# Folding the attention projection weights in eight pieces inside the first layer norm, evacuated by ScalarE

**Trace summary.** How to read it: one execution, slowest core, us unless ns; L and a number is a source line. 1 busy time by engine, 2 the same in 40 slices (tenths; PEclk the granted TensorE clock), 3 DMA queues, 4 the chain that set the end, 5 groups by cost and what they waited for, 6 DMA issues and landing times.

```text
span 2179.6 us, 67607 instructions
## 1 busy us (share of the span) xinstructions
PE 1913.8 (88%) x19065; PEld 1653.8 (76%) x19065; DVE 1409.2 (65%) x6352; ACT 1357.3 (62%) x4709; POOL 1413.3 (65%) x2164
## 2 busy tenths in 40 slices
PE   4898869999999999999878878777999999999985
PEld 3777757777777777777656666666999999999974
DVE  5777677777777777777754545453666666666655
ACT  3545457888888888888845555553555555555531
POOL 6777407777777777777746767775565565566554
PEclk8999969999999999999998999998999999999999
DMA  8899699960000000000021111111222222222248
GB/s 185 171 179 174 153 423 418 422 229 3 0 0 0 0 0 0 0 0 0 0 68 46 50 48 51 50 52 49 68 68 68 67 69 68 68 68 68 68 159 307
DMA packets 159491, 213.42 MB, mean 98 GB/s; under 512 B 28400, under 2 KB 128556, under 8 KB 149804
## 3 DMA queue, kind: packets, MB, share of 16 engines
q1 hardware_dynamic: 140166, 172.54, 27.0%
q0 software_dynamic: 18944, 38.60, 5.4%
q10 hardware_dynamic: 320, 1.54, 0.3%
HBM read 91.62 MB, written 120.98 MB: 98 GB/s over the span
## 4 chain that ended last, share of the span: by engine, by line
PE 57%; DVE 26%; issue 6%; DMA 4%; ACT 3%; POOL 2%; DVEq 1%; SPq 0%; POOLq 0%; ACTq 0%
PE bank L1660 13%; PE bank L1679 12%; PE bank L581 5%; DVE work L1109 5%; DVE region L1109 4%; PE bank L877 4%; PE bank L866 4%; DVE region L1123 3%; PE bank L1361 3%; PE bank L813 3%; PE bank L1371 3%; DMA xT<-routed_rows 2%; PE bank L803 2%; PE bank L859 2%; ACT xT L1411 2%
## 5 line engine op out<-in xcount | busy, mean ns | idle before, releaser
L1739 POOL DMA_INDIRECT routed_rows<-xT x300 | 349.8, 1166 | 246.3 <-DVE xT L1726 156.3
L1689 ACT ACTIVATE xT<-bank,xT 128x128 f32<-128x128 f32 x1200 | 343.2, 369 | 256.6 <-PE bank L1660 255.8
L1702 DVE COPY xT<-region 128x1028 f32 x302 | 213.8, 708 | 222.2 <-issue 203.1
L1606 POOL DMA_INDIRECT slot_rows<-xT,work x284 | 275.8, 971 | 124.0 <-issue 81.3
L1660 PE MATMUL bank<-xT 128*128 128x128 f32 x2408 | 333.2, 282 | 0.0
L1679 PE MATMUL bank<-xT 128*128 128x128 f32 x2400 | 317.8, 275 | 0.0
L1660 PEld LDWEIGHTS bank<-xT 128*128 128x128 f32 x2408 | 293.4, 192 | 9.6
L1679 PEld LDWEIGHTS bank<-xT 128*128 128x128 f32 x2400 | 293.0, 192 | 0.0
L974 POOL TENSOR_SCALAR work<-work 128x128 f32<-128x128 f32 x512 | 180.8, 381 | 82.9 <-DVE work L1115 82.9
L974 POOL TENSOR_SCALAR region<-region,work 128x128 f32<-128x128 f32 x512 | 181.0, 383 | 78.1 <-DVE work L1115 78.1
L534 POOL COPY work<-region 32x1792 f32<-32x1792 f32 x48 | 167.5, 3490 | 65.7 <-DMA region<-in_x_dram 50.7
(11 more groups left out here) (265 smaller groups left out, 4239.7 us busy)
## 6 DMA issues: line engine op xcount, KB each, us to landing
slot_rows<-region SPq DMA_DIRECT2D x73, 1040.0 KB, 22.3
region<-in_x_dram SPq DMA_DIRECT2D x192, 196.0 KB
xT<-slot_rows SPq DMA_DIRECT2D x302, 65.0 KB
xT<-routed_rows SPq DMA_DIRECT2D x17, 1024.0 KB, 7.8
region<-in_L_ffn_re_w_dram SPq DMA_DIRECT2D x32, 256.0 KB, 5.7
routed_rows<-xT POOLq DMA_INDIRECT x300
slot_rows<-xT,work POOLq DMA_INDIRECT x284, 2.3
out_dram<-xT SPq DMA_DIRECT2D x17, 256.0 KB, 5.3
```

What stands on the lines that cost most here:

```text
L1606: nc.gpsimd.indirect_dma_start(slot_rows, bass.IndirectOffsetOnAxis(ap=send_to[q][:, j, k:k + 1], axis=0), send[q][:, j, k, :], None).then ...
L1689: nc.scalar.activation(act_r[u % 2][:, k, :], bank[2 + u % 2][:, k * 128:(k + 1) * 128], ACT.Gelu, bias=tile_w[u % 3][:, 2 * HIDDEN + k:2 ...
L1702: nc.vector.tensor_copy(tile_w[c % 3].unsqueeze(1), expert_w[:, bass.ds(e, 1), :]).then_inc(w_ready, 1)
L1739: nc.gpsimd.indirect_dma_start(routed_rows, bass.IndirectOffsetOnAxis(ap=y_to[u], axis=0), y_row[u], None).then_inc(y_sent[u], 16)
```

**Old kernel.**

| what | value |
|---|---|
| time, median of 3 | 2185.34 us (2180.52 to 2185.78) |
| profiled execution: its own time / its span | 2181.41 us / 2179.6 us |
| busy share of the span: PE, DVE, ACT, POOL | 88%, 65%, 62%, 65% |
| first instruction of the folding on TensorE (bias transposes) | 256.43 us |
| first `turn` of the norm on TensorE | 263.85 us |
| last `put` of the norm ends | 312.79 us |
| from one `back` to the next, mean of 14 (273.46 to 308.86 us) | 2.53 us |
| granted TensorE clock, 262 to 266 us / 274 to 282 us | 1.00 / 0.50 |
| VectorE busy, ScalarE busy, 274 to 282 us | 7.07 us, 4.44 us |
| filling of `slot_rows` by DMA, issued after the folding | 73 transfers, 1040 KB each |

**Reference program.**

```python
h = concat([tok_embed(x), tree_positions(x_txt)], axis=1)          # 64 images x 142 rows x 128
h = h + attn(layernorm(h), Wl, bl, Wq, Wk, Wv, Wo, bo)
h = h + moe_ffn(layernorm(h), gate_w, re_w1, ...)

def attn(x, Wl, bl, Wq, Wk, Wv, Wo, bo):                           # 16 heads of 32
    xh = einsum('bsi,hoi->bhso', x, Wl) + bl[None, :, None, :]
    Q = einsum('bhsi,hid->bhsd', xh, Wq)                           # K and V likewise
    ...
    return cat @ Wo.T + bo
```

**Modification.** The folding leaves its place ahead of the norm and is cut into eight pieces: bias transposes; four times four heads; the transposes of `Wo`; the folded biases; the output bias. Piece n is computed by TensorE at the end of group n of the norm and evacuated by ScalarE at group n + 1, between the square root and the `put`. The pieces use banks 4 and 5 in turn, so `turn` runs two groups ahead (banks 0 to 3) in place of three. VectorE has none of the folding left.

```diff
+        FOLD_PIECES = QUADS + 4
+        def fold_bank(n):
+            return bank[4 + n % 2]
-        def fold_pe(pe):
+        def fold_pe(pe, n):
+            into = fold_bank(n)
+            if n >= 2:
+                pe.wait_ge(fold_ev, n - 1)
+            if n == 0:
+                pe.wait_ge(attnw_in, 160)
+                pe.wait_ge(ffnb_in, 80)
...
+            elif n <= QUADS:
                 for k in range(QH):
-                    last = nc.tensor.matmul(bank[j][:, k * 96:(k + 1) * 96], wl_sb[:, 4 * j + k, :],
-                                            wqkv_sb[:, 4 * j + k, :, :], start=True, stop=True)
+                    h = QH * (n - 1) + k
+                    last = nc.tensor.matmul(into[:, k * 96:(k + 1) * 96], wl_sb[:, h, :], wqkv_sb[:, h, :, :], start=True, stop=True)
...
             last.then_inc(fold_mm, 1)
+        def fold_act(act, n):
+            got = fold_bank(n)
+            act.wait_ge(fold_mm, n + 1)
+            if n == 0:
+                nc.scalar.copy(blT, got[:, 0:16])
+                nc.scalar.copy(gate_wT[:, :], got[:, 16:32])
+                last = nc.scalar.copy(b1T[:, :], got[:, 32:104])
+            elif n <= QUADS:
+                q = QH * (n - 1)
+                last = nc.scalar.copy(qkv_w[:, :, q:q + QH, :], got[:, 0:QH * 96].rearrange("p (h c d) -> p c h d", h=QH, c=3))
...
+            last.then_inc(fold_ev, 1)
-        def fold_dve(dve):
...
-        TURN_AHEAD = 3
+        TURN_AHEAD = 2
...
                 back(g)
                 if g + TURN_AHEAD < NGROUPS:
                     turn(g + TURN_AHEAD)
+                if g < FOLD_PIECES:
+                    fold_pe(pe, g)
...
                 nc.scalar.activation(sd_n[:, g % 2, 0:n], meanvar_n[:, g % 2, 0:n, 1], ACT.Sqrt, bias=eps_col[:, :]).then_inc(n1_sd, 1)
+                if 0 < g <= FOLD_PIECES:
+                    fold_act(act, g - 1)
                 if g:
                     put(g - 1)
                 act.wait_ge(n1_scaled, g + 1)
...
         def weights_sp(sp):
             sp.wait_ge(piece_mm, RING + PIECES * TURNS_1)
-            sp.wait_ge(fold_mm, QUADS + 3)
+            sp.wait_ge(fold_mm, FOLD_PIECES)
             fill_sp(sp)
...
-            fold_dve(dve)
             dve.wait_ge(cls_done, 1)
             norm1_dve(dve)
...
             pe.wait_ge(cls_done, 1)
-            fold_pe(pe)
-            pe.wait_ge(fold_ev, FOLD_EV)
             norm1_pe(pe)
```

More of the change, by code:

```diff
@@ L208, in setup_pe @@
             nc.tensor.transpose(bank[7][:, 66:67], poly_row[:, :], ident[0:1, 0:1]).then_inc(setup_mm, 1)
-        def fold_pe(pe):
[L211 to L217, removed]
-                for k in range(QH):
-                    last = nc.tensor.matmul(bank[j][:, k * 96:(k + 1) * 96], wl_sb[:, 4 * j + k, :],
-                                            wqkv_sb[:, 4 * j + k, :, :], start=True, stop=True)
-                last.then_inc(fold_mm, 1)
-            for k in range(QUADS):
-                last = nc.tensor.transpose(bank[4][:, k * 128:(k + 1) * 128], wo_sb[:, k * 128:(k + 1) * 128], ident[:, :])
-            last.then_inc(fold_mm, 1)
[L225 to L238, removed]
@@ new lines, in build @@
+        FOLD_PIECES = QUADS + 4
[8 more added lines that the diff above has]
+                pe.wait_ge(ffnb_in, 80)
+                nc.tensor.transpose(into[:, 0:16], bl_raw, ident[0:HEADS, 0:HEADS])
+                nc.tensor.transpose(into[:, 16:32], gate_raw, ident[0:EXPERTS, 0:EXPERTS])
+                last = nc.tensor.transpose(into[:, 32:104], b1_raw, ident[0:ALL_EXPERTS * FB, 0:ALL_EXPERTS * FB])
+            elif n <= QUADS:
+                for k in range(QH):
+                    h = QH * (n - 1) + k
+                    last = nc.tensor.matmul(into[:, k * 96:(k + 1) * 96], wl_sb[:, h, :], wqkv_sb[:, h, :, :], start=True, stop=True)
+            elif n == QUADS + 1:
+                for k in range(QUADS):
+                    last = nc.tensor.transpose(into[:, k * 128:(k + 1) * 128], wo_sb[:, k * 128:(k + 1) * 128], ident[:, :])
+            elif n == QUADS + 2:
+                for c in range(3):
+                    for h in range(HEADS):
+                        g, q = divmod(h, QH)
+                        if c == 2:
+                            g, q = q, g
+                        last = nc.tensor.matmul(into[32 * q:32 * q + 32, c * QUADS + g:c * QUADS + g + 1],
+                                                wqkv_sb[:, h, c, :], blT[:, h:h + 1], start=True, stop=True)
+            else:
+                pe.wait_ge(fold_ev, n)
+                for k in range(QUADS):
+                    last = nc.tensor.matmul(into[:, 0:1], woT[:, k, :], qkv_b[:, 2 * QUADS + k:2 * QUADS + k + 1],
+                                            start=(k == 0), stop=(k == QUADS - 1))
+            last.then_inc(fold_mm, 1)
@@ new lines, in fold_act @@
+        def fold_act(act, n):
[8 more added lines that the diff above has]
+                last = nc.scalar.copy(qkv_w[:, :, q:q + QH, :], got[:, 0:QH * 96].rearrange("p (h c d) -> p c h d", h=QH, c=3))
+            elif n == QUADS + 1:
+                last = nc.scalar.copy(woT[:, :, :], got[:, :].rearrange("p (k d) -> p k d", k=QUADS))
+            elif n == QUADS + 2:
+                last = nc.scalar.copy(qkv_b[:, :], got[:, 0:3 * QUADS])
+            else:
+                last = nc.scalar.activation(out_b[:, :], got[:, 0:1], ACT.Identity, bias=bo_col[:, :])
+            last.then_inc(fold_ev, 1)
@@ L277, in setup_dve @@
             nc.vector.tensor_copy(posc[:, :], bank[7][:, 65:67]).then_inc(setup_ev, 1)
-        def fold_dve(dve):
[L280 to L293, removed]
         SETUP_EV = W_BANKS + 2
-        FOLD_EV = QUADS + 3
+        FOLD_EV = QUADS + 4
         tok_i = sb("tok_i", [IMAGES, TEXT], I32)
```

**After the run.** Run time went up by 1.0%.

The changed kernel takes 2208.91 us (median of 3, 2207.1 to 2212.2) against 2185.34 us before. The ratio is 1.0102 with a 95% interval of 1.0074 to 1.0130: slower by about 1%.

What follows compares the result with a forecast made beforehand. Only the first norm and the folding ahead of it run where the change acts, so each microsecond there moves the end: -7.4 + 12 + 22 = +26.6 us, perhaps 1 to 2 less; predicted 2210 us, range 2197 to 2218.

Steps and rivals of the forecast that it cites:

- The folding's own stretch: Ahead of the first norm: the change takes away the folding's stretch, 256.43 to 263.85 us, a saving of 7.4 us.
- With `turn` two groups ahead: About 8 norm groups without a piece: VectorE's stats wait for `turn`, about 4.1 us a group, +12 us in all.
- With a piece: Eight norm groups: ScalarE meets the piece's evacuation ahead of `put`; 42 us against 20, so +22 us.
- its lower end: Norm at full granted clock: transposes and pieces halve, the loss is about 13 us; this sets the range's 2197 us.
- The late fill by DMA: The fill starts some 38 us later, but its reader waits for the end of attention; nothing counted.
- The other side: Pieces and copies fit TensorE's and ScalarE's idle time, lead of two suffices, 7.4 us kept: 2178 us; faster given 4%.
- the first argument: The case for 2178 us: pieces and copies fit in 1.02 us of TensorE and ScalarE idle time before each `put`.
- 26.6 us in all: Whole kernel: -7.4 + 12 + 22 = +26.6 us, perhaps 1 to 2 less from the shorter start and small pieces.
- The second wait: ScalarE's wait for the piece ahead of `put` in the eight groups with a piece, put at +22 us.

**Why the prediction was right.**

The main cause of the measured outcome, 2208.91 us against 2185.34, is that the change put two new waits into the loop of the first layer norm, which the kernel passes 18 times with nothing else to do. VectorE waits for the transposes ahead of its statistics (`turn`), which now run only two groups ahead, and ScalarE waits for each piece of the weight folding before it copies the norm's own result (`put`). With both waits taken out again, and the pieces left inside the norm's groups, the stretch from the end of the tree to the end of the norm ("the stage") fell by 30.2 us, from 80.32 to 50.07 us (57.49 before). That kernel took 2177.96 us beside 2188.5 for the kernel before in the same set of runs, 0.45% less (ratio 0.9955, 0.9933 to 0.9976). Some 6 of the 30.2 us, by an estimate from TensorE's times at half clock, are there only because TensorE was then granted nearly full clock during the pieces.

- *The folding's own stretch of 7.4 us is saved.* Right. From the tree's last write to the first transposition back (`back`) it was 13.47 us before and 6.06 after.
- *With `turn` two groups ahead VectorE waits for it in each group, and a group takes 4.1 us in place of 2.53.* Right, to the size. Of the nine intervals without a piece six took 4.06 to 4.10 us, one 4.42, and the last two 3.59 and 2.47. Over the nine it is +12.2 us, where +12 was said. With this lead alone changed in the kernel before, 14 of 17 intervals took 4.06 or 4.07 us and the kernel 2211.14 us beside 2188.5, so this wait by itself makes a loss as large as the whole change's (ratio 1.0111, 1.0078 to 1.0145).
- *With a piece, ScalarE takes the piece's copy ahead of `put`, while TensorE computes the piece only behind `back` and `turn`: 5.5 us for four heads.* Right in mechanism: 5.39 us at half clock, with ScalarE idle for 3.53 us. The sum was too large: +22 us was said, +18.0 measured. This term was mis-sized because it had the half clock for all pieces, and so 42 us for the eight intervals, which took 37.94. Two of the four with heads ran wholly or mostly at full clock, in 3.73 and 4.01 us in place of 5.5, and that is most of the difference. The other four took 4.23, 4.69, 5.51 and 5.00 where about 5 each was said. At half clock a piece of heads added 1.66 us to the chain against 1.5 estimated, and its copy took 0.48 us against 0.6; the two errors nearly cancel. The prediction had named the full clock, as what would set its lower end.
- *The late fill by DMA costs nothing.* It started some 37 us later, at about 301 us. The kernel with only the lead shortened began it at the old time and was no faster than the changed one. With the lead restored alone the fill also began at about 301 us, and the program outside the stage took 2119.6 us, the shortest of all six profiled executions. So no run shows a cost of it.
- *The other side: pieces and copies fit into idle time, 2178 us.* As argued, the order of the instructions forbade it, and the lead of two didn't suffice. With both mended (lead of three, each piece copied one group later) the kernel took 2177.96 us. But the idle time that the first argument counts on was there for TensorE at nearly full clock only: at half clock it needs 3.59 us for `back`, `turn` and a piece of heads, and a group lasts 2.53.
- *26.6 us in all, 2210 us.* The stage gave +22.8 us. The median moved by 23.6 us, inside the range of 2197 to 2218. That the forecast lies within 1.1 us of the measured 2208.91 is partly luck. The second wait was 4 us too large in it, only 1 to 2 us were taken off, and two medians of the kernel before differ by 3 us (2185.34 and 2188.5).

The two waits don't add up. The lead restored alone takes 12.4 us off the stage (to 67.88 us), the copy one group later alone takes 6.3 us off (to 74.05 us), both together 30.2 us. In a group with a piece they lie side by side, and the longer one sets the interval: eight such intervals took 37.94 us with both waits, 37.41 with only ScalarE's, 31.71 with only VectorE's, and 19.69 with neither. Taking one of them out of such a group therefore saves at most the difference to the other. The clock adds to the surplus: the 19.69 us were run mostly at full clock, the 31.71 mostly at half.

What stays open: the parts of the program that no kernel here changes differed by up to 7 us between the profiled executions (2119.6 to 2126.8 us outside the stage), and 4.7 us of the 27.5 us between the two spans lie there. They follow no edit. Nor did any run hold the clock at one level, so the share of the clock in the fastest kernel's gain is an estimate.

**What to carry to other kernels.**

Before a job is put into "idle time" of a pipelined loop, write the loop as a ring of who waits for whom in program order: an evacuation placed in front of the loop's own work must find its input already computed, which taking it one turn later gave here without a cost that the traces show. Then sum what each engine has to do in one turn, at both levels of the clock: the job is free only where that stays below the turn. Banks taken from the lead of a loop are paid for in every turn, also those without the extra job: here 1.5 us a group for one stage of lead. The Trainium skill (Perfetto Trace Analysis, section "Optimization Strategy") names both sides: interleaving regimes may help, and a gap that repeats steadily on the engine that should be saturated can mean too few buffers. The traces agree with both, with 0.45% gained once the order and the lead were right, and 1.87 us before VectorE's stats in each group of the norm when a stage of lead was missing.

**What the runs showed of the hardware.**

TensorE's granted clock was 0.50 (1.2 GHz) in the norm of the kernel before from 274 to 282 us, where it was busy 6.19 of 8 us. In the kernel without the two waits it was 0.94 and 0.92 in the two stretches of 266 to 282 us, mostly the upper level of 2.4 GHz, with TensorE busy 6.96 and 6.83 of 8 us with transposes and pieces; it was 0.50 again from 282 to 286 us. With the lead of two and the later copy the granted clock was 0.50 over 276 to 280 us, with TensorE busy 3.59 of 4 us. A piece of four heads took 1.03 us in the timeline at full clock and 1.86 at half. The pieces cost the fastest kernel nothing: its eight groups with a piece took 19.69 us, the same eight intervals 19.93 before.

ScalarE copied a 128x384 piece out of its bank (PSUM, TensorE's result memory) in 0.48 us, where VectorE had taken 0.56 in the kernel before. The Trainium skill (VectorE: DVE Perf Modes, section "The TRN2 errata") gives ScalarE 172 cycles and one per element at 1.2 GHz from PSUM, and VectorE 120 and, without a faster mode, one per element at 0.96 GHz; by that page's figures I estimate 0.46 and 0.53 us, and the traces agree within 7%.
